# Two transformer layers with self- and cross-attention: residual sums in PSUM, a gate product in two banks, an earlier place for weight quarters, and new instruction orders

### What does this kernel compute?

```
# layer 0: 16 heads of 64
h = layernorm(x);  x = attention(h, h) + x
h = layernorm(x);  x = attention(h, ctx) + x
h = layernorm(x);  a, g = split(h @ ff_w1 + ff_b1);  x = (a * gelu(g)) @ ff_w2 + ff_b2 + x
# layer 1: 16 heads of 8, with biases
h = layernorm(x);  x = x + mha(h, h)
h = layernorm(x);  x = x + mha(h, ctx)
h = layernorm(x);  x = x + gelu(h @ mlp_w1.T + b1) @ mlp_w2.T + b2
```

### What does the change do?

In layer 1's output products (`o`) and in layer 0's `down`, a matmul of the identity with X now opens the accumulation, so that PSUM holds the new residual; the row statistics of the layer norms behind them read it there, and X is written by a copy instead of an add. The last gate product is written to both T banks, two blocks of 128 columns each, with a signal after each half. The transfers of weight quarters 1 and 2 are issued ahead of the context and of the cross-attention's value weights. All four lists are new; PE's has 45 `warm` where it had 57.

```diff
 ORDER = { "pe":            (cut to the stretches spoken of)
-  ... k00 warm00 q00 warm00 warm00 warm00 warm00 warm00 q01 k01 SP00 v12 v00 v02 SP01 q02 k02 warm00 T00 T01 q03 v01 SP02 k03 v03 T02 PV00
+  ... k00 q00 warm00 ctx10 warm00 warm00 k01 q01 SP00 v12 k02 SP01 v02 q02 T00 v01 T01 v00 q03 SP02 k03 v03 T02 PV00
...
-  PV32 o30 ln20 PV33 o31 o32 o33 gate00 up00 ln21 warm00 warm00 warm00 warm00 down00 gate01 up01 down01 k51 ln30 q41 q40 ln31 k40
+  ln20 PV32 o30 gate00 PV33 o31 o32 o33 up00 down00 ln21 gate01 up01 down01 k51 ln30 warm00 warm00 warm00 warm00 q40 q41 ln31 k40
...
-  o40 R43 PV43 o41 o42 o43 warm00 v50 ln40 warm00 warm00 warm00 q50 q51 SP50 warm00 warm00 warm00 warm00 warm00 warm00
-  SP51 warm00 warm00 warm00 T51 T50 SP52 R50 PV50 T52 T53 SP53 T54 R51 T55 R52 PV51 T56 T57 PV52 o50 R53 PV53 o51 o52
-  o53 warm00 warm00 warm00 ln50 warm00 warm00 up10 up11 down10
+  o40 R43 PV42 PV43 o41 o42 o43 warm00 warm00 ln40 warm00 warm00 q50 q51 SP50 v50 warm00 warm00 warm00 warm00 warm00
+  SP51 T51 R50 T50 SP52 warm00 T53 T52 R51 SP53 PV50 T54 T55 PV51 T56 R52 T57 o50 R53 PV52 PV53 o51 o52 o53 warm00 ln50
+  warm00 warm00 warm00 up10 up11 down10
 "dve":
-  add30 stat21 z21 up00 scale10 ln21 down00 stat30 up01 z30 down01 stat31 ln30 z31 k51 ln31 ... add40 stat40 z40 ... add50 stat50 z50
+  add30 stat21 up00 z21 ln21 stat30 down00 up01 z30 stat31 down01 ln30 z31 k51 ln31 ... stat40 add40 z40 ... stat50 add50 z50
 sync:
                 sp.dma_start(full(ident), ident_in).then_inc(consts_loaded, 16)
+                sp.dma_start(wqk_f[:, 1, :, :], wqk_sa[1, :, :, :]).then_inc(wqk_loaded[1], 16)
                 sp.dma_start(C[:, :, :], ctx_in.rearrange("(t p) d -> p t d", p=P)).then_inc(ctx_loaded, 16)
+                sp.dma_start(wqk_f[:, 2, :, :], wqk_sa[2, :, :, :]).then_inc(wqk_loaded[2], 16)
                 sp.dma_start(full(wv0[1]), wv0_ca).then_inc(w_loaded["wv0c"], 16)
-                for j in range(1, 4):
-                    sp.dma_start(wqk_f[:, j, :, :], wqk_sa[j, :, :, :]).then_inc(wqk_loaded[j], 16)
+                sp.dma_start(wqk_f[:, 3, :, :], wqk_sa[3, :, :, :]).then_inc(wqk_loaded[3], 16)
                 sp.dma_start(full(wv0[0]), wv0_sa).then_inc(w_loaded["wv0"], 16)
 tensor, "o":
+                        if layer == 1 and i == 0:
+                            pe.wait_ge(x_bias, nth(x_bias, "z", 3 + cross, 0))
+                            mm(b[:, 0:D], ident[:, :], X[:, 0, :], start=True, stop=False)
 tensor, "gate" (last one):
-                            g = 4 * BLOCKS - 1
-                            pe.wait_ge(t_copied(g), nth(t_copied(g), *block_task("T", g)))
+                            for g in (4 * BLOCKS - 2, 4 * BLOCKS - 1):
+                                pe.wait_ge(t_copied(g), nth(t_copied(g), *block_task("T", g)))
+                                o = t_bank[c // 2][:, (c % 2) * P:(c % 2 + 1) * P]
 tensor, "down":
+                        if u == 0:
+                            pe.wait_ge(x_bias, nth(x_bias, "z", 2, i))
+                            mm(b[:, 0:D], ident[:, :], X[:, i, :], start=True, stop=False)
 vector, "stat":
+                        elif u == 3:
+                            dve.wait_ge(side_ready, nth(side_ready, "down", 0, i))
+                        else:
+                            dve.wait_ge(o_part, nth(o_part, "o", u, 3))
+                        tokens = X[:, i, :]
+                        if u >= 3:
+                            tokens = side_bank[counts.bank[("down", 0, i) if u == 3 else ("o", u, 0)]][:, 0:D]
-                        nc.vector.bn_stats(stats[:, i, :], X[:, i, :]).then_inc(stats_done, 1)
+                        nc.vector.bn_stats(stats[:, i, :], tokens).then_inc(stats_done, 1)
 vector, "z":
+                        if u >= 3:
+                            dve.wait_ge(x_ready, nth(x_ready, *x_update(u, i)))
 vector, "add" of layer 1, and "down" of layer 0:
-                        tt_op(X[:, tt, :], side_bank[counts.bank["o", u, 0]][:, 0:D], X[:, tt, :], ALU.add).then_inc(x_ready, 1)
+                            nc.vector.tensor_copy(X[:, tt, :], total).then_inc(x_ready, 1)
```

More of the change, by code:

```diff
@@ L66 @@
     "pe": """
[L67 to L74, removed]
@@ L75 @@
-        o40 R43 PV43 o41 o42 o43 warm00 v50 ln40 warm00 warm00 warm00 q50 q51 SP50 warm00 warm00 warm00 warm00 warm00 warm00
-        SP51 warm00 warm00 warm00 T51 T50 SP52 R50 PV50 T52 T53 SP53 T54 R51 T55 R52 PV51 T56 T57 PV52 o50 R53 PV53 o51 o52
-        o53 warm00 warm00 warm00 ln50 warm00 warm00 up10 up11 down10
+        warm00 warm00 warm00 warm00 warm00 warm00 warm00 warm00 warm00 warm00 ln01 warm00 ln00 warm00 warm00 warm00 warm00
+        warm00 warm00 warm00 warm00 warm00 warm00 warm00 k00 q00 warm00 ctx10 warm00 warm00 k01 q01 SP00 v12 k02 SP01 v02 q02
@@ new lines @@
+        T00 v01 T01 v00 q03 SP02 k03 v03 T02 PV00 SP03 k11 T04 T03 k10 SP10 PV01 o00 T05 k12 T06 SP11 PV02 T07 k13 T10 PV03
+        SP12 T11 o01 o02 T12 o03 v11 T13 SP13 PV10 ln10 T15 T14 q20 q21 PV11 SP20 T16 o10 PV12 SP21 T17 o11 v10 T21 T20 PV13
+        SP22 o12 o13 T23 PV20 SP23 T22 ln11 v13 q30 T24 PV21 SP30 o20 q31 T25 T26 SP31 PV22 T30 T27 o21 SP32 PV23 T31 T32 SP33
+        PV30 T33 o22 o23 T34 T35 PV31 T36 T37 ln20 PV32 o30 gate00 PV33 o31 o32 o33 up00 down00 ln21 gate01 up01 down01 k51
@@ L78 @@
+        ln30 warm00 warm00 warm00 warm00 q40 q41 ln31 k40 k42 k43 SP40 k41 warm00 warm00 k50 SP41 T41 vbias00 T40 SP42 vbias01
+        T42 v40 T43 v41 SP43 R40 T44 PV40 T45 PV41 R41 T46 R42 T47 o40 R43 PV42 PV43 o41 o42 o43 warm00 warm00 ln40 warm00
+        warm00 q50 q51 SP50 v50 warm00 warm00 warm00 warm00 warm00 SP51 T51 R50 T50 SP52 warm00 T53 T52 R51 SP53 PV50 T54 T55
+        PV51 T56 R52 T57 o50 R53 PV52 PV53 o51 o52 o53 warm00 ln50 warm00 warm00 warm00 up10 up11 down10
     """,
     "act": """
-        wsplit00 ctx10 wsplit01 k00 q00 wsplit02 q01 k01 wsplit03 v12 S00 v00 v02 S01 q02 k02 S02 q03 T00 v01 S03 T01 k03 S04
@@ L81 @@
[L81 to L84, removed]
@@ L85 @@
-        T47 R43 v50 q50 q51 S50 S51 S52 T50 S53 S54 R50 S55 T53 S56 S57 R51 R52 T57 R53 up10 up11
+        wsplit00 wsplit01 k00 q00 ctx10 wsplit02 k01 wsplit03 q01 S00 v12 k02 S01 v02 q02 S02 v01 T01 v00 q03 S03 T00 k03 S04
+        S05 T02 v03 PV00 S06 k11 T03 k10 S07 PV01 T04 S10 T05 k12 S11 PV02 T06 T07 S12 k13 S13 PV03 T10 S14 T11 S15 T12 v11
+        T13 S16 PV10 T14 T15 q20 S17 q21 PV11 S20 PV12 S21 T16 T17 S22 S23 PV13 v10 T20 S24 T23 PV20 S25 T22 S26 q30 v13 S27
+        T24 S30 q31 T25 PV21 T26 S31 S32 PV22 T27 S33 T30 S34 PV23 T31 T32 S35 S36 PV30 T33 S37 T34 T35 PV31 T37 T36 PV32
@@ L86 @@
+        gate00 PV33 gate01 k51 q40 k40 k42 q41 k43 k41 S40 S41 k50 S42 T41 T40 S43 S44 v40 T42 v41 S45 R40 S46 S47 R41 R42 R43
+        q50 q51 S50 S51 v50 S52 S53 R50 T50 S54 T52 S55 S56 S57 R51 R52 T57 R53 up10 up11
     """,
     "dve": """
-        stat01 stat00 z00 z01 ln00 ln01 wsplit00 wsplit01 k00 q00 q01 k01 S00 S01 N00 ctx10 S02 N01 q02 k02 wsplit10 S03 q03
-        N02 S04 S05 k03 N03 N04 S06 S07 N05 N06 wsplit11 S10 k10 k11 N07 N10 S11 k12 S12 N11 N12 S13 k13 S14 N13 S15 add00
-        stat10 S16 z10 N14 ln10 N15 S17 N16 q20 N17 S20 S21 N20 S22 S23 N21 N22 q21 N23 S24 add10 S25 stat11 N24 z11 S26 ln11
@@ L91 @@
[L91 to L94, removed]
@@ L95 @@
-        down10
+        stat01 stat00 z01 z00 ln01 ln00 wsplit00 wsplit01 k00 q00 ctx10 k01 S00 q01 S01 N00 k02 S02 N01 q02 S03 N02 wsplit10
+        q03 S04 S05 k03 N03 N04 S06 S07 N05 wsplit11 k11 S10 k10 N06 S11 N07 k12 S12 N10 N11 S13 N12 k13 S14 S15 N13 N14 add00
+        stat10 N15 z10 S16 ln10 scale10 N16 S17 q20 N17 S20 S21 N20 q21 N21 S22 S23 T21 N22 N23 S24 add10 S25 stat11 N24 z11
+        S26 ln11 N25 S27 q30 N26 S30 S31 N27 N30 S32 S33 q31 N31 N32 S34 S35 N33 N34 S36 S37 N35 N36 add20 stat20 N37 z20 ln20
@@ L96 @@
+        add30 stat21 up00 z21 ln21 stat30 down00 up01 z30 stat31 down01 ln30 z31 k51 ln31 scale11 q40 k40 k42 S40 k43 S41 q41
+        k41 S42 S43 R40 k50 S44 vbias00 vbias01 R41 S45 T43 S46 S47 R42 PV40 T44 T45 R43 T46 T47 PV41 PV42 PV43 stat40 add40
+        z40 ln40 q50 S50 S51 q51 S52 R50 S53 T51 S54 R51 S55 T53 S56 S57 T54 R52 T55 R53 PV50 T56 PV51 PV52 PV53 stat50 add50
+        z50 ln50 down10
     """,
     "pool": """
-        stat00 stat01 wsplit02 wsplit03 z00 stat10 vclear10 z01 stat11 z11 z10 stat20 z20 stat21 stat30 z21 stat31 z30 z31 R40
@@ L99 @@
-        R41 R42 R43 stat40 z40 R50 R51 R52 R53 stat50 z50
+        stat01 stat00 wsplit02 z00 wsplit03 vclear10 stat10 z10 z01 stat11 stat20 z11 z20 stat21 stat30 z21 stat31 R40 R42 R41
+        z30 R43 z31 stat40 z40 R50 R51 R52 R53 stat50 z50
     """,
@@ L169, in signals_of @@
         "vbias": [("side_ready", "pe", 1), ("bias_ready", "dve", 1)],
-        "gate": [("side_ready", "pe", 1), ("gelu", "act", 4)],
+        "gate": [("side_ready", "pe", 2 if task == LAST_GATE else 1), ("gelu", "act", 4)],
         "down": [("side_ready", "pe", 1), ("x_ready", "dve", 1)],
@@ L581, in _ @@
```

(48 more changed lines are left out.)

### What does the profiler show before the change?

How to read it: one execution, slowest core, us unless ns; L and a number is a source line. 1 busy time by engine, 2 the same in 40 slices (tenths; PEclk the granted TensorE clock), 3 DMA queues, 4 the chain that set the end, 5 groups by cost and what they waited for, 6 DMA issues and landing times.

```text
span 145.4 us, 3657 instructions; the slowest of 8 cores (143.1 to 145.4 us)
## 1 busy us (share of the span) xinstructions
PE 131.8 (91%) x1262; PEld 109.8 (75%) x1262; DVE 100.6 (69%) x287; ACT 104.6 (72%) x326; POOL 17.5 (12%) x38
## 2 busy tenths in 40 slices
PE   7899999999999999999999998977999956899773
PEld 7799477799978789878888888955787755766562
DVE  1455789899787968896899716777797443888420
ACT  3037789989978989787999864478899614798430
POOL 3403310000005000040000111210031020001110
PEclk9999999999999999999999999999999999999985
DMA  3799999960000000000000000000000000000000
GB/s 62 179 286 311 216 361 300 387 240 9 0 5 0 0 5 0 0 7 0 0 5 0 2 5 0 0 0 2 5 0 0 5 0 0 0 5 2 2 5 18
DMA packets 4018, 8.81 MB, mean 61 GB/s; under 512 B 832, under 2 KB 1568, under 8 KB 3872
## 3 DMA queue, kind: packets, MB, share of 16 engines
q1 hardware_dynamic: 3456, 7.82, 18.1%
q10 hardware_dynamic: 432, 0.36, 1.0%
q0 software_dynamic: 112, 0.39, 1.0%
HBM read 8.50 MB, written 0.07 MB: 59 GB/s over the span
## 4 chain that ended last, share of the span: by engine, by line
PE 68%; DMA 9%; issue 7%; ACT 5%; DVE 5%; SPq 2%; POOL 1%; ACTq 0%; DVEq 0%; POOLq 0%
PE bank L672 15%; PE bank L700 11%; PE bank L641 9%; DMA wv_sa_s<-in_wv_sa 9%; PE bank L725 6%; PE bank L607 4%; PE bank L764 3%; ACT probs L822 3%; PE bank L572 2%; PE bank L705 2%; PE bank L654 2%; PE bank L752 2%; PE bank L532 2%; PE bank L520 2%; PE bank L596 1%
## 5 line engine op out<-in xcount | busy, mean ns | idle before, releaser
L822 ACT ACTIVATE probs<-bank,neg_max 128x256 f32<-128x256 f32 x96 | 45.1, 497 | 5.0 <-DVE neg_max L925 5.0
L925 DVE TENSOR_REDUCE neg_max<-bank 128x2 f32<-128x512 f32 x48 | 31.9, 684 | 7.3 <-PE bank L654 3.6
L672 PE MATMUL bank<-ident,probs 128*128 128x128 f32 x192 | 27.8, 278 | 0.4 <-ACT probsT L834 0.3
L834 ACT ACTIVATE probsT<-bank 128x512 f32<-128x512 f32 x40 | 24.4, 619 | 2.2 <-PE bank L672 2.2
L672 PEld LDWEIGHTS bank<-ident,probs 128*128 128x128 f32 x192 | 21.2, 141 | 4.2 <-issue 3.3
L822 ACT ACTIVATION_READ_ACCUMULATOR probs<-bank,neg_max 128x1 f32 x96 | 22.0, 230 | 0.0
L933 DVE TENSOR_SCALAR probs<-probs,rd 128x256 f32<-128x256 f32 x64 | 19.9, 353 | 1.1
L532 PE MATMUL bank<-ones 128*128 128x128 f32 x114 | 16.9, 296 | 1.1 <-DVE ones L865 1.1
L700 PE MATMUL bank<-probsT,v 128*64 128x128 f32 x256 | 17.5, 279 | 0.0
L532 PEld LDWEIGHTS bank<-ones 128*128 128x128 f32 x114 | 15.3, 208 | 1.3 <-DVE ones L865 1.1
L700 PEld LDWEIGHTS bank<-probsT,v 128*64 128x64 f32 x256 | 13.7, 136 | 2.5 <-issue 1.7
(11 more groups left out here) (105 smaller groups left out, 219.4 us busy)
## 6 DMA issues: line engine op xcount, KB each, us to landing
wo_s<-in_wo SPq DMA_DIRECT2D x1, 1024.0 KB, 17.2
probsT<-in_wqk_sa SPq DMA_DIRECT2D x3, 256.0 KB, 8.7
wv_sa_s<-in_wv_sa SPq DMA_DIRECT2D x1, 512.0 KB, 12.8
wq_ca_s<-in_wq_ca SPq DMA_DIRECT2D x1, 512.0 KB, 14.4
wo_s<-in_wo SPq DMA_DIRECT2D x1, 512.0 KB, 16.7
vcols<-in_vcols SPq DMA_DIRECT2D x1, 512.0 KB, 18.5
w_0s<-in_w SPq DMA_DIRECT2D x1, 512.0 KB, 18.0
wqk_sa_s<-in_wqk_sa SPq DMA_DIRECT2D x1, 512.0 KB, 17.2
```

The lines of the kernel that those rows point to most:

```text
L672: last = nc.tensor.transpose(t_bank[g % 2][:, kb * 256 + j * P:kb * 256 + (j + 1) * P], probs[:, g % 4, j, kb * P:(kb + 1) * P], ident[:, :])
L822: last = fn(probs[:, g % 4, j, :], score_bank[score_bank_of(g)][:, j * S:(j + 1) * S], ACT.Exp, bias=neg_max[:, g % 4, j:j + 1], accum_out ...
L834: fn(probsT[:, g % 4, :, :].rearrange("p a b -> p (a b)"), t_bank[g % 2][:, :], ACT.Copy).then_inc(t_copied_act, 1)
L925: nc.vector.tensor_reduce(neg_max[:, g % 4, :], scores, AX.X, ALU.max, negate=True).then_inc(max_done, 1)
```

### How long did it take before?

| | before |
|---|---|
| median of 3 runs | 147.4 us (146.89 to 148.65) |
| the profiled execution's own time | 147.38 us |
| its span, slowest core | 145.4 us (other cores 143.1 to 145.2) |
| TensorE matmul busy | 131.8 us (91%) |
| TensorE weight load busy | 109.8 us (75%) |
| ScalarE busy | 104.6 us (72%) |
| VectorE busy | 100.6 us (69%) |
| GpSimd busy | 17.5 us (12%) |
| granted TensorE clock, mean of the slowest core | 0.983 |

### What happened to the run time?

The kernel now needs 2.8% more time.

The change made the kernel slower: 151.86 us median (151.36 to 154.39) against 148.03 us of the kernel before on the same chip, a ratio of 1.0275 with a 95% interval of 1.0219 to 1.0331. The forecast was 144.6 us.

What follows compares the result with a forecast made beforehand. TensorE was taken to bound layer 0 from 17 to 87 us, single dependency chains the rest. Savings of 1.0 + 0.95 + 0.65 + 0.24 = 2.8 us gave 144.6 us, range 142.7 to 146.7.

Steps and rivals of the forecast that it cites:

- That unit 5's new lists change nothing but one `warm`: Layer 1's cross-attention: never stated; besides the add leaving the chain, only one warm matmul fewer was priced, 0.24 us.
- Start: Start of layer 0: earlier quarters 1 and 2, and two products moved before the value-weight wait, save 1.0 us.
- Feed-forward of layer 0: Layer 0 behind ln21: warm matmuls (0.95) and down00 (0.89) leave the chain, gate00 joins before o31; net 0.95 us saved.
- The copy in front of ln30: Layer 0's end: the chain goes through ln30 instead of stat31, with the copy ahead on VectorE all the same; nothing.
- Residual in PSUM: Layer 1, at stat40 and stat50: the add (0.30 us and some 0.02 of handover) leaves the chain; 0.65 us saved together.
- while TensorE waits: At stat40 and stat50: the identity matmul was to run in TensorE's waiting time, within the 0.65 us saving.
- One `warm` fewer before q50: Layer 1's cross-attention, before its query product: one warm matmul fewer saves 0.24 us, a third of 0.73.
- The strongest way to slower: Around 125 us: 12 fewer warm matmuls drop the clock, 4 to 6 us of TensorE work doubles; about 149 us; slower 0.04.

### Why was the prediction wrong?

The kernel took 151.86 us against 148.03 before (ratio 1.0275), where 144.6 was forecast. The main cause, about half of the loss, is the place of one task in VectorE's new list. In layer 1's cross-attention the scaling of the first weighted sum, which frees the one PSUM bank that all weighted sums share, stands behind a reciprocal that waits for the last exponential of the unit. TensorE idles 1.7 us in front of the second weighted sum, and this sum, with the transposes, copies and sums behind it, comes after the last exponential instead of beside it. From the transpose of the layer norm ahead of the unit to that of the one behind it took 21.27 us on every core, and 19.48 before. With this task alone moved ahead of the copies and the reciprocal it took 19.69, and the ratio to the kernel before fell from 1.0275 to 1.0129; with the whole lists of this unit put back it took 19.62, and the ratio fell to 1.0042. The rest of the loss lies at the start (0.6 us), around the feed-forward part of layer 0 (0.8 us) and, as far as can be told, in falls of the granted clock. The trace shows why the place alone is enough: the sum was ready 2.4 us before it was scaled, and VectorE's tasks ran in the order of its list. The Trainium skill says it of VectorE in "DVE: scalar operands, raw-bit mode, write accounting and state across instructions", section "Flops that outlive an instruction": "The DVE's queue is one in-order queue". The traces agree, in this unit to the task.

The steps of the prediction:

- **That unit 5's new lists change nothing but one `warm`.** This is the step that failed, and it was not even stated: the prediction priced the places that the chain of waits before went through, and put the rest of layer 1's cross-attention at nothing. It measured +1.8 us, of which the one task moved takes back 1.6. The shift could have been read off the change: it needed the question which semaphore each task of VectorE waits for, and what then stands behind it.
- **Start, forecast -1.0 us; measured +0.6.** The step was that TensorE could do two products more while it waited for the value weights. But that wait was small: 0.28 us on the slowest core, and on the other seven TensorE was idle for 0.05 us or less from the first q/k product to the first weighted sum; `warm` matmuls filled the rest. With the new lists that stretch took 17.0 us on calm cores against 16.4, and TensorE idles 0.8 us in it: 0.48 ahead of the context's transpose, which now stands behind two products, and 0.32 ahead of k02, each time until VectorE has emptied a bank. On core 7, where quarter 0 was late, TensorE had besides run out of `warm` matmuls at 8.8 us, stood idle for 2.6 us until 11.42, and had its clock at half from about 12.0 to 15.4 us: 0.21 us from product to product instead of 0.12. With the order of the transfers alone put back the time stayed (152.08 us, ratio 1.0295); with the lists of the start as well the stretch was 16.4 us again and the ratio 1.0215. So the lists cost the 0.6; whether the new order of the transfers makes a late core later is open.
- **Feed-forward of layer 0, forecast -0.95 us; measured +0.8.** The mis-sized step is that all of the `warm` (0.95) and of down00 (0.89) behind ln21 would go. The last gate product now waits 0.71 us for VectorE's copy of ln21, so that it starts 1.01 us behind ln21's transpose where it was 1.98: 0.97 us won and not 1.84. gate00 ahead of o31 puts the add of unit 3 0.90 us later, as reckoned (0.89). Three terms more were put at nothing: down00 waits for `hidden` on VectorE and stands in front of ln21, whose transpose starts 2.49 us behind that add and not 2.18; ln30's transpose starts only behind the copy of X, 1.18 us behind k51 and not 0.86; and the four `warm` behind it, with VectorE, put q40 0.18 us later. With 0.05 us between the gate product and k51 these sum to the +0.8. The copy in front of ln30 is the place that the prediction called "nothing". With the residual of `down` as before, q40 came 0.37 us sooner and ln40 did not; with the old lists of this part and that residual kept, the loss to q40 was again 0.8 us, all of it made by the identity matmuls and by this copy. The gate product in two banks was not tried alone; no trace shows a cost of it.
- **Residual in PSUM, forecast -0.65 us.** The step in itself holds: from the last weighted sum to the transpose behind it the chain is 0.39 us shorter at ln40 and at ln50. But both gains are used up elsewhere. From q40 to ln40 it is 22.5 us before and after, because two weighted sums of the self-attention wait 0.52 and 0.41 us for VectorE's scaling in the new lists, and the last of them starts 0.41 us later behind q40. From ln40 to ln50, with the old lists of the unit, it is 19.62 us against 19.48. There one part is plain: the identity matmul did not run "while TensorE waits". It stands between the third and the fourth weighted sum, which are 1.32 us apart with it and 1.11 without. The second weighted sum is 0.3 us later too, and why is open.
- **One `warm` fewer before q50, forecast -0.24 us.** Nothing: from ln40's transpose to that product it is 0.90 us in both, since VectorE makes h (0.41 us) in that time.
- **The strongest way to slower, forecast as 149 us with a chance of 0.04.** Its place was right: in unit 5 the clock fell on 14 of 40 cores with the new lists and their fewer `warm`, and on 1 of 24 with the old, at 0.8 to 1.3 us each. The chance was too small, but that the kernel did get slower does not bear it out: the main cause is another, and the profile of the kernel after shows no fall there, but two at the start and one of any length behind ln50. That fewer `warm` make the falls is likely and not shown, as no run changed them alone. The Trainium skill says in "TensorE: Matmul & The Clock Gate", section "What's actually happening", that the throttled state is the default one and that activity lifts it. The rows agree at the start, where the fall at 12 us on core 7 came behind 2.6 us of idle; in unit 5 the same busy times stood ahead of a fall in one run and of none in another.

Since the kernel's time is that of its slowest core, a fall on one core in eight is often paid, in the kernel before too. Over all executions the median span of a core was 144.2 us before and 147.7 after; with unit 5 put back it was 144.9.

### What carries over to other kernels?

A kernel whose engines run fixed lists can lose as much by one task's place as a change gains. When lists change, look on each engine for a task that frees a buffer and see what it now stands behind: if that waits for the end of the unit, the buffer does too. Before work is moved into a wait, look how long the wait is and on how many cores it shows: here it was 0.28 us, on one core of eight. And before a filler matmul is taken out, ask what TensorE does when the data it covers for come late on one of the eight cores.

### What did the runs show of the hardware?

- Stretches of this kernel repeat to a few hundredths of a microsecond on all cores as long as the clock holds: unit 5 took 19.60 to 19.63 us on eight cores, 21.27 to 21.30 in the kernel after. In this stretch one profile of eight cores is therefore enough to tell apart two orders of work that differ by 0.1 us, where the kernel's own time moves by 1 us from execution to execution.
- The first q/k product, which waits for quarter 0 (256 KB), started at 9.2 to 11.4 us within one execution, on cores that all do the same, and at 8.7 to 10.3 us with the old order of the transfers. Which core is late differs from run to run.
- Statistics read from PSUM cost the same as from SBUF: 0.30 us for 128x128 in both places.
